# Weight preparation placed in the row schedule, and the mid-layer rows halved by token and turned by crossbar DMA

### What is the reference?

```python
h = emb[x] + pos[:T]
for l in range(2):
    wei = softmax(causal((h @ wq[l]) @ (h @ wk[l]).T / 16))
    z = (wei @ (h @ wv[l])) @ wo[l]
    h = layer_norm(h + z, ga[l], ba[l])                     # the rows in the middle of a layer
    h = layer_norm(h + relu(h @ wup[l] + bup[l]) @ wdown[l] + bdown[l], gm[l], bm[l])
h = h + gated_slot_attention(layernorm(h))                  # 4 heads, 64 slots, scan over the tokens
h = h + shared_expert(layernorm(h)) + top2_of_8_experts(layernorm(h))
```

### Which lines change?

Two parts. First, the preparation of the weights becomes rows of the schedule (`weight_rows`): the first layer's weights are loaded first, the second layer's and the attention's are loaded from ScalarE's queue after the first layer's are halved, and each first use waits for its own weight. The staging of expert weights goes through one buffer and one pair, a third at a time, paced over the groups; the attention stage no longer waits for it. Second, `y/P` goes: `y/A` and `y/D` halve the rows by token into a pair that lies over the layer's v (`HMP` over `VO`), and `y/S` turns it with two crossbar transfers; v's eviction of the next group waits for that transfer.

```diff
     row("v/P", 1.35, ["x/S"])
-    row("v/A", .62, ["v/P"], ["z/P"])
+    row("v/A", .62, ["v/P"], ["z/P", "y/S"])
...
-    row("m1/A", .85, ["mroot/G"], ["y/P", "hr/G"])
+    row("m1/A", .85, ["mroot/G"], ["y/D", "hr/G"])
...
-    row("y/P", .45, ["m3/G"])
-    row("y/A", .62, ["y/P"], ["up3/P"])
+    row("y/A", .62, ["m3/G"])
     row("y/D", .74, ["y/A"])
+    row("y/S", 3.0, ["y/D"], ["up3/P"])
...
-        row(f"up{q}/P", 1.35, ["y/D"] + [p + "/P" for p in prev])
+        row(f"up{q}/P", 1.35, ["y/S"] + [p + "/P" for p in prev])
...
+def weight_rows():
+    rows = [("lx/L", 5.0, []), ("ids/D", 1.5, ["lx/L"]), ("ids/P", .3, ["ids/D"]), ("idx/D", .3, ["ids/P"]),
+            ("lc/L", 9.0, ["lq.0/L"]), ("nws/D", 1.2, ["lc/L"])]
+    for l in range(2):
+        prev = ("lx/L", "wd.0/A")[l]
+        rows += [(f"lq.{l}/L", 6.0, [prev]), (f"lu.{l}/L", 5.0, [f"lq.{l}/L"]), (f"ld.{l}/L", 5.0, [f"lu.{l}/L"])]
+        rows += [(f"wt{w}.{l}/P", .55, [f"lq.{l}/L"]) for w in range(3)]
+        rows += [(f"wt{w}.{l}/A", .62, [f"wt{w}.{l}/P"]) for w in range(3)]
+        rows += [(f"mm0.{l}/P", 1.8, [f"wt0.{l}/A", f"wt1.{l}/A"]), (f"mm1.{l}/P", 1.8, [f"wt2.{l}/A"])]
...
+    rows.append(("la/L", 6.0, ["ld.1/L"]))
...
     def turn_of(at, g):
-        if at[:2] in ("sl", "st") and at[2] in "012" or at[:3] in ("arr", "kee") and at[4] in "wve":
-            return 12.0 * g - 120.0
+        if at[:2] in ("sl", "st", "kw") and at[2] in "012" or at[-1] == "M":
+            return PACE * 2.0 * g
...
+                def turn_y(g, l):
+                    if g:
+                        sp.wait_ge(*filled(g - 1, f"up3.{l}"))
+                    sp.wait_ge(yl_made[l], g + 1)
+                    for j in range(G):
+                        sp.dma_start(HTY[l][:, :, :, j * P:(j + 1) * P].rearrange("p a k t -> p (a k) t"),
+                                     HMP[l][:, j].rearrange("p a d -> p (a d)"), transpose=True).then_inc(y_turned[l], 16)
...
-                    elif stem == "y":
-                        pe.wait_ge(mid_ready[l], g + 1)
-                        turn(g, HM[l], n)
                     elif stem == "up":
-                        pe.wait_ge(*taken(g, f"y.{l}"))
+                        if g == 0 and q == 0:
+                            pe.wait_ge(s_slo, LOW[f"wu.{l}"])
+                        pe.wait_ge(y_turned[l], 16 * G * (g + 1))
...
                     elif stem == "y":
-                        past(g - 1, f"up3.{l}")
-                        high(g, n, HTY[l][:, 0], yh_ready[l])
+                        past(g, f"z.{l}")
+                        act.wait_ge(mid_ready[l], g + 1)
+                        act.activation(HMP[l][:, :, 0], HM[l], ACT.Copy).then_inc(yh_ready[l], 1)
...
                     elif stem == "v":
                         past(g - 1, f"z.{l}")
+                        after(y_turned[l], 16 * G * g)
                         take(g, n, flat(VO[l]), scale=IWS)
...
-                        low(g, n, HTY[l])
+                        dve.tensor_tensor(HMP[l][:, :, 1], HM[l], HMP[l][:, :, 0], ALU.subtract).then_inc(yl_made[l], 1)
```

More of the change, by code:

```diff
@@ L181, in stage_rows @@
     for k in range(3):
[L182 to L185, removed]
+        ready = ([f"st{k - 1}/D"], []) if k else ([], [("st2/D", 1)])
+        kept = ([f"kw{k - 1}/S"], []) if k else ([], [("kw2/S", 1)])
+        rows += [(f"sl{k}/S", .5, *ready), (f"arrive{k}/M", 30.0, [f"sl{k}/S"], []),
+                 (f"st{k}/A", .55, [f"arrive{k}/M"] + kept[0], kept[1]), (f"st{k}/D", .62, [f"st{k}/A"], []),
+                 (f"kw{k}/S", .5, [f"st{k}/D"], [])]
+    return rows
+def weight_rows():
[7 more added lines that the diff above has]
+        rows += [(f"mm0.{l}/P", 1.8, [f"wt0.{l}/A", f"wt1.{l}/A"]), (f"mm1.{l}/P", 1.8, [f"wt2.{l}/A"])]
+        for w in range(2):
+            rows += [(f"mm{w}.{l}/A", .62, [f"mm{w}.{l}/P"]), (f"mm{w}.{l}/D", .72, [f"mm{w}.{l}/A"])]
+        for n in "ud":
+            rows += [(f"w{n}.{l}/A", 1.95, [f"l{n}.{l}/L"]), (f"w{n}.{l}/D", 2.3, [f"w{n}.{l}/A"])]
+    rows.append(("la/L", 6.0, ["ld.1/L"]))
+    for n in range(5):
+        rows += [(f"at{n}/P", .55, ["la/L"]), (f"at{n}/A", .9, [f"at{n}/P", "nws/D"]), (f"at{n}/D", .9, [f"at{n}/A"])]
+    return [(*r, []) for r in rows]
 OPENS = {"score/P": ["A0", "A1"], "vs/P": ["B0", "B1"], "decay/P": ["D"], "router/P": ["rl"], "rank/P": ["rk"]}
-OPENS |= {f"{n}.{l}/P": [f"{n}.{l}"] for l in range(2) for n in ("t", "v", "sc", "pt", "z", "y", "up0", "up1", "up2", "up3")}
+OPENS |= {f"{n}.{l}/P": [f"{n}.{l}"] for l in range(2) for n in ("t", "v", "sc", "pt", "z", "up0", "up1", "up2", "up3")}
 OPENS |= {f"dn0.{l}/P": [f"dn.{l}"] for l in range(2)}
@@ L193 @@
 SHUTS = {f"{n}.{l}/A": f"{n}.{l}" for l in range(2) for n in ("v", "pt", "up0", "up1", "up2", "up3")}
-SHUTS |= {f"{n}.{l}/D": f"{n}.{l}" for l in range(2) for n in ("t", "sc", "z", "y", "dn")}
+SHUTS |= {f"{n}.{l}/D": f"{n}.{l}" for l in range(2) for n in ("t", "sc", "z", "dn")}
 SHUTS |= {f"{n}/D": n for n in ("gx", "q", "k", "fv0", "fv1", "A0", "A1", "gz", "B0", "B1", "o", "ot")}
@@ L197 @@
 SHUTS |= {"el0/D": "eg0", "em0/D": "eu0", "el1/D": "eg1", "em1/D": "eu1", "ey/D": "ey"}
-ONCE = {"gp/A": ("keepw/S",), "B0/D": ("keepw/S",), "B1/D": ("keepw/S",), "ews/S": ("o1.0/A",), "tab0/D": ("rank/D",)}
+OPENS |= {f"{n}.{l}/P": [f"{n}.{l}"] for l in range(2) for n in ("wt0", "wt1", "wt2", "mm0", "mm1")}
+OPENS |= {f"at{n}/P": [f"at{n}"] for n in range(5)} | {"ids/P": ["ids"]}
+SHUTS |= {f"wt{n}.{l}/A": f"wt{n}.{l}" for l in range(2) for n in range(3)} | {"idx/D": "ids"}
+SHUTS |= {f"mm{n}.{l}/D": f"mm{n}.{l}" for l in range(2) for n in range(2)} | {f"at{n}/D": f"at{n}" for n in range(5)}
+ONCE = {"ews/S": ("o1.0/A", "kw2/S"), "tab0/D": ("rank/D",), "gather.0/G": ("idx/D",), "o1.1/A": tuple(f"at{n}/P" for n in range(5)),
+        "q/P": ("at0/D",), "k/P": ("at1/D",), "fv0/P": ("at2/D", "at3/D"), "w/P": ("at4/D",)}
+for l in range(2):
+    ONCE |= {f"t.{l}/P": (f"mm0.{l}/D",), f"v.{l}/P": (f"mm1.{l}/D",), f"up0.{l}/P": (f"wu.{l}/D",), f"dn0.{l}/P": (f"wd.{l}/D",)}
 def schedule(rows, groups, banks=8):
@@ L220, in schedule @@
     end, todo = {}, dict.fromkeys(us, 0)
-    clock = dict.fromkeys("PADGSL", 0.0)
+    clock = dict.fromkeys("PADGSLM", 0.0)
     since, held, bank = [0.0] * banks, [False] * banks, {}
@@ L236, in begin @@
                 t = max(t, end[n, g - c] + HOP[n[-1]])
-        if g == 0 and at in ONCE:
-            n, c = ONCE[at][0], groups[ONCE[at][0]] - 1
+        for n in ONCE.get(at, ()) if g == 0 else ():
+            c = groups[n] - 1
             if (n, c) not in end:
@@ L386, in build @@
         SLOT = 512
-        NSLOT = 66
+        NSLOT = 68
         arena = sb("arena", [P, NSLOT * SLOT])
@@ L409, in build @@
         EMB = tok(cut())
-        H, UM, HM, HR, UO, VO, HRX, TT, HTX, HTY, SM, PT, RT, AP = ([None] * NL for _ in range(14))
+        H, UM, HM, HR, UO, VO, HRX, TT, HTX, HTY, SM, PT, RT, AP, HMP = ([None] * NL for _ in range(15))
         for l in range(NL):
             H[l] = tok(cut())
-            UM[l], HM[l], HR[l], UO[l], VO[l] = (tok(cut()) for _ in range(5))
+            UM[l], HM[l], HR[l], UO[l] = (tok(cut()) for _ in range(4))
+            a = cut()
+            VO[l], HMP[l] = tok(a), a.bitcast(F16).rearrange("p (j a d) -> p j a d", j=G, a=2)
             HRX[l] = cut().bitcast(F16).rearrange("p (j a d) -> p j a d", j=G, a=2)
@@ L438, in build, with raw @@
         ZO, XP = (pair(cut(), KB) for _ in range(2))
[L441 to L446, removed]
+        STAGE = cut()
+        EW = cut().bitcast(F16).rearrange("p (a k d) -> p a k d", a=2, k=KB)
+        assert taken_slots[0] <= NSLOT
+        def raw(n):
+            return cut(n).rearrange("p (w k d) -> p w k d", w=n, k=KB)
+        QKVO, RUP, RDN, WT = ([None] * NL for _ in range(4))
+        for l in range(NL):
+            taken_slots[0] = (first_layer, second_layer)[l]
+            QKVO[l] = raw(4)
+            RUP[l], RDN[l] = cut(4), cut(4)
+            WT[l] = raw(3)
+            assert taken_slots[0] <= (second_layer, late)[l]
+        ATT = raw(5)
+        assert taken_slots[0] <= late
+        ids = arena[0:SEQS, late * SLOT:late * SLOT + 3 * P].rearrange("p (a t) -> p a t", a=3)
+        xi, xf, xneg = ids[:, 0].bitcast(I32), ids[:, 1], ids[:, 2]
         taken_slots[0] = 0
@@ L457, in build @@
         TAB = [cut(2) for _ in range(2)]
+        te, tfirst, tcount, trow, wrow = (TAB[0][:, n:n + NTP] for n in range(NE * NTP, NE * NTP + 5 * NTP, NTP))
         XR = [tok(cut()) for _ in range(NXR)]
@@ L468, in build @@
         s_const = sem("const_made")
-        s_sfull = sem("setup_bank_full")
         s_shi = sem("weight_high_made")
         s_slo = sem("weight_low_made")
-        s_rawt = sem("raw_transposed")
-        stage_full = [sem(f"expert_stage_full{n}") for n in range(NSTAGE)]
+        stage_full = sem("expert_third_loaded")
+        stage_high = sem("expert_high_made")
+        stage_low = sem("expert_low_made")
```

(190 more changed lines are left out.)

239 lines of the change are left out of this document (54 added, 185 removed).

### What did one profiled run look like?

How to read it: one execution, slowest core, us unless ns; L and a number is a source line. 1 busy time by engine, 2 the same in 40 slices (tenths; PEclk the granted TensorE clock), 3 DMA queues, 4 the chain that set the end, 5 groups by cost and what they waited for, 6 DMA issues and landing times.

```text
span 2236.8 us, 52352 instructions
## 1 busy us (share of the span) xinstructions
PE 2095.8 (94%) x18981; PEld 1818.4 (81%) x18981; DVE 1749.4 (78%) x4027; ACT 1434.8 (64%) x3251; POOL 1302.1 (58%) x1577
## 2 busy tenths in 40 slices
PE   3489999999999999999999999998897999999998
PEld 2378888888888888888888888887786888898887
DVE  3476678998889988899889898887787666665787
ACT  3377877677776777776777767766532555454565
POOL 0366556666566665666666666554313666664775
PEclk7699999999999999999999999999898999999999
DMA  6661023232232322323323323243255565744776
GB/s 181 187 176 29 16 72 82 81 119 86 87 85 81 113 92 86 86 81 101 104 77 90 86 79 121 70 121 132 100 167 174 177 205 170 231 121 119 219 218 183
DMA packets 240318, 268.92 MB, mean 120 GB/s; under 512 B 127296, under 2 KB 168192, under 8 KB 240064
## 3 DMA queue, kind: packets, MB, share of 16 engines
q1 hardware_dynamic: 203184, 183.06, 27.1%
q0 software_dynamic: 32400, 81.06, 12.6%
q10 hardware_dynamic: 4480, 1.46, 0.4%
HBM read 137.55 MB, written 138.15 MB: 123 GB/s over the span
## 4 chain that ended last, share of the span: by engine, by line
PE 35%; DVE 10%; DMA 7%; issue 6%; POOL 3%; ACT 2%; SPq 0%; DVEq 0%; POOLq 0%; ACTq 0%
PE bank L1225 12%; PE bank L907 7%; DMA xs_by_expert<-arena,SIDX 4%; PE bank L957 4%; PE bank L1313 3%; PE bank L1382 2%; DMA arena<-xs_by_expert,ridx 2%; PE bank L1359 2%; POOL xs_by_expert L1700 2%; DVE arena L1795 1%; PE bank L1292 1%; PE bank L916 1%; DMA arena<-x_pairs 1%; DVE arena L1746 1%; PE bank L1430 1%
## 5 line engine op out<-in xcount | busy, mean ns | idle before, releaser
L1527 ACT ACTIVATE arena<-bank,bupc 128x256 f32<-128x256 f32 (+1 forms) x1024 | 403.9, 523 | 27.9 <-PE bank L1225 27.6
L1225 PE MATMUL bank<-arena,Wup 128*128 128x256 f16 x3072 | 375.6, 274 | 10.7 <-DVE arena L1832 5.6
L1313 PE MATMUL bank<-Wdn,arena 128*128 128x256 f16 x3072 | 366.8, 273 | 3.0 <-DVE arena L1795 2.9
L1225 PEld LDWEIGHTS bank<-arena,Wup 128*128 128x128 f16 x3072 | 297.3, 98 | 59.5 <-issue 12.5
L1313 PEld LDWEIGHTS bank<-Wdn,arena 128*128 128x128 f16 x3072 | 297.6, 98 | 38.9 <-DVE arena L1795 4.2
L907 PE MATMUL bank<-arena 128*128 128x256 f16 x2760 | 321.9, 274 | 5.3 <-DMA arena<-x_pairs 4.3
L907 PEld LDWEIGHTS bank<-arena 128*128 128x128 f16 x2760 | 269.7, 98 | 39.5 <-DMA arena<-x_pairs 6.6
L1652 POOL TENSOR_TENSOR arena<-arena,gb 128x512 f32<-128x512 f32 x128 | 167.8, 1318 | 194.2 <-ACT arena L1470 193.4
L1795 DVE TENSOR_TENSOR arena<-arena 128x512 f16<-128x512 f32 x256 | 248.5, 976 | 19.6 <-ACT arena L1527 17.9
L1700 POOL DMA_INDIRECT xs_by_expert<-arena,SIDX x128 | 126.9, 991 | 166.4 <-issue 131.3
L1662 POOL DMA_INDIRECT arena<-in_L_tok_emb,idx x64 | 66.9, 1045 | 205.0 <-DVE arena L1759 142.1
(11 more groups left out here) (226 smaller groups left out, 4695.8 us busy)
## 6 DMA issues: line engine op xcount, KB each, us to landing
xs_by_expert<-zero SPq DMA_DIRECT2D x32, 2048.0 KB, 9.4
y_by_slot<-arena SPq DMA_DIRECT2D x71, 256.0 KB, 2.4
h_rows<-arena SPq DMA_DIRECT2D x32, 256.0 KB, 2.5
x_pairs<-arena SPq DMA_DIRECT2D x32, 256.0 KB, 2.0
arena<-x_pairs SPq DMA_DIRECT2D x32, 256.0 KB, 4.6
arena<-h_rows SPq DMA_DIRECT2D x32, 256.0 KB, 5.0
out<-arena SPq DMA_DIRECT2D x32, 256.0 KB, 2.8
expert_weights<-arena SPq DMA_DIRECT2D x10, 768.0 KB, 4.6
```

What stands on the lines that cost most here:

```text
L1225: i = pe.matmul(dst, lhs, rhs, start=(n == 0), stop=(n == len(pairs) - 1))
L1313: i = pe.matmul(ps(g, n)[:, j * D:(j + 1) * D], xa[:, k, j * P:(j + 1) * P], wa[:, k], start=q + j + k + p == 0, stop=q == 3 and j == G - ...
L1527: i = act.activation(dst[:, m], ps(g, n)[:, m * GT:(m + 1) * GT], ACT.Relu, scale=IWS, bias=bupc[:, l, 2 * q + m:2 * q + m + 1])
```

### What were the times without the change?

| what | value |
|---|---|
| time, median of 3 | 2238.52 us (2236.17 to 2246.99) |
| profiled execution: its time, its span | 2238.86 us, 2236.8 us |
| PE busy | 2095.8 us, 94% |
| DVE, ACT, POOL busy | 1749.4 (78%), 1434.8 (64%), 1302.1 us (58%) |
| mean DMA rate | 120 GB/s |
| crossbar transfers (x and the rows to the experts) | 192, median 2.5 us from issue to landing |
| clears of the expert rows, 2 MB each, same queue | 32, median 9.4 us from issue to landing |

### What did the forecast say?

The prediction took TensorE to bound both changed stretches, differently. From 2238.5 us it took 30 us for the middle and 35 us for the start, giving 2173 us, range 2142 to 2210.

### Did it help?

Change in run time: -2.5%.

The changed kernel took 2184.82 us, median of 4 (2183.61 to 2185.61), against 2242.22 us for the kernel before in the same session: ratio 0.9745, 95% interval 0.9716 to 0.9774, 57 us less.

A forecast was written before the change was run, and what follows sets the result against it.

The forecast's parts named there:

- The early start: Start of the kernel: preparing only the first-needed weights before the first groups was counted as 35 us saved.
- the first embedding 43 us earlier: Start of the kernel: with only tables, tokens and one layer's weights needed first, embedding estimated at 20 to 25 us.
- The expert thirds: Start of the kernel: the 30 loads of expert weights were to fall between the first groups, where PE has idle time.
- The middle: From 300 to 1460 us: crossbar transfers replace PE's transposes of rows y; 30 us saved, some of the gap filled by VectorE's waits.
- 143 ns each, together 36.7 us: PE's f32 transposes of rows y: 85.4 us for 596 gave the price each, applied to 256 of them.
- work taken from PE comes off almost whole: From 300 to 1460 us: PE is busy 1150.72 of 1160 us, so its removed work should shorten the time nearly fully.
- the sum: Whole kernel: 2238.5 - 30 - 35 = 2173 us.
- The strongest way to slower: Up projections wait in order for the crossbar: 64 turns each stalling PE 2 us more, 128 us, giving 2302 us.

### Why the prediction came out

The forecast was 2173 us in a range of 2142 to 2210; the measured time is 2184.82 us. The change made the kernel 57 us faster, 0.9745 of the time before. The main cause is two gains that add: with only the weight preparation moved into the schedule the kernel was 30.3 us faster, with only the middle rows turned by crossbar transfers 28.6 us. That both came within 5 us of their forecasts is partly luck, as the terms behind them show. Two landmarks below are the first product with `Wao`, near the end of the first group's attention, and the last one, in the last group's.

- **The early start, put at 35 us: 30 us, mis-sized by 5.** The forecast had the first embedding 43 us earlier; it came 41.0 us earlier (66.79 to 25.76 us). A lead at the first row is not a lead at the end: the embeddings of groups 1 and 2 had leads of 38 and 27 us (84.15 to 45.97, 105.56 to 78.22), and with the preparation alone the first product with `Wao` had 24.8. From there to the last such product nothing was gained (1360.1 against 1361.2 us); the rest of the 30 us lies behind it, where two profiles of the changed kernel differ by 5.5 us. One part of the loss is seen. ScalarE issued the late weight loads between 43 and 55 us and group 1's halving stood behind them; with these issues moved to SyncE the embeddings of groups 2 and 3 came 8 us earlier and the kernel took 2177.7 us, though the interval of that ratio (0.9715 to 0.9748) overlaps that of the changed kernel. What took the rest of the lead is not shown. The expert thirds, which the forecast had between the first groups, were loaded until 1240 us.
- **The middle, put at 30 us: 28.6 us alone, about 27 us on top of the preparation (0.9867 to 0.9745 of 2238 us). Right in size, not in its terms.** The step "143 ns each, together 36.7 us" failed: a run of 8 transposes takes 1.04 us and one of 4 takes 0.60, so one costs 110 ns and 256 cost 28 us. The Trainium skill, "TensorE: Matmul & The Clock Gate", in "Part 4: PE-mode transpose", gives about 275 ns for a 128x128 bf16 transpose inside a kernel, most of it access latency; the trace agrees with 273 to 275 ns for the f32 ones here. The 110 ns are the step from one to the next when they follow each other. The step "work taken from PE comes off almost whole" is not settled: 256 transposes added to the kernel with the preparation alone cost 17 us, 60% of their 28, while taking them out gave 28.6 us, but together with another order of rows and the two points that follow.
- **A cost that was not in the sum.** In the first groups PE has nothing else to do while a crossbar transfer is under way. With the turn alone PE waited 45.1 us for crossbar transfers between 60 and 200 us, against 31.8 before, 9.5 us of it for the new turns, and the first product with `Wao` came 13.7 us later; on top of the preparation it came 9.0 us later.
- **A gain that was not in the sum.** With the turn alone the 31 other groups went faster by 41 us (1361.2 to 1319.9 us from the first to the last `Wao` product), more than the 28 us of the transposes. PE was idle there 23.3 us instead of 26.4 and busy 1296.6 instead of 1334.8. Of these 38 us less, 23 are 212 fewer transposes there, at 110 ns; the other 15 came off the other matmuls, 11548 instead of 11560. By the kernels' own `schedule` the crossbar turn puts TensorE's rows in another order, which the preparation alone hardly does; that is the likely source of the 15 us, but no run changes the order alone.
- **The strongest way to slower did not happen.** It had each of 64 turns stall PE 2 us, behind clears of 2 MB. In the whole changed kernel PE waited for the new turns 4.4 us, in 2 waits, and ScalarE's eviction of v 3.2 us, in 3. The new turns landed in 2.3 to 5.0 us, median 2.4, and between 300 and 1400 us PE waited for no crossbar transfer at all: other groups' rows filled that time.
- **A way that the forecast left out.** Another order of the same rows can cost as much as the change brought. With the first four groups' middle rows back on TensorE the kernel took 2254.87 us, 72 us more. PE came 19 times to a bank that VectorE had not yet freed (62.9 us of waits between 300 and 1400 us, against 6.6 us of waits for VectorE in the changed kernel), and the granted clock in that stretch fell from 1.00 to 0.97, by estimate another 30 us of its 1100.

### What carries over to other kernels?

Price an instruction of a pipelined engine by what one more of it adds to a run (8 take 1.04 us, 4 take 0.60: 110 ns), not by its share of the busy time (143 ns). What is added to an engine that is busy 99% may still come on only in part, here 17 of 28 us, because its idle time shrinks. A transfer in place of engine work is free where other groups fill the wait and costs its latency while the engines fill, so look at both stretches. Where a greedy simulation orders the rows, every edit draws a new order: test an edit's parts apart, and look for a wait that comes back in each group before blaming the edit itself.

### What did the runs show of the hardware?

- What stands behind DMA issues on an engine waits for them. On ScalarE an issue took 0.38 to 0.49 us at first and 1.2 to 2.9 us once several loads were under way, so that 11 loads took its queue from 43.3 to 55.2 us. An activation that began at 43.56 us ran beside them; the next row began at 55.31 us, after 9.84 us of idle time.
- In the kernel with the first four groups' middle rows back on TensorE the granted clock was 0.51 (the lower level, 1.2 GHz) from 642 to 652 us, around a wait of 6.65 us for a bank. The 24 products behind that wait took 5.28 us; 24 of the same shape elsewhere took 2.78 us.
- VectorE's low half of the hidden rows, with two SBUF operands of 128x512, took 976 ns on average before, 923 with the turn alone, 900 with the preparation alone and 850 in the changed kernel, with medians of 680 to 685 and single ones of up to 1.8 us, while halves of that size that read a bank took 678 to 692 ns on average in every one of them. The Trainium skill, "SBUF — State Buffer", in "SBUF: two separate sides", says that a VectorE instruction with two SBUF inputs and a GpSimd instruction that reads SBUF lock each other out of a shared port for a whole instruction. These numbers fit that, but no run here isolates GpSimd.
